# Attention with a quantised layer behind it: softmax sums turned and added on VectorE, and a last pair without the predicated copy

## Chip, cores and metric

One core of a Trainium2 chip runs the whole program. The metric is device time in microseconds of one execution; the median of several is given. The profile is of one execution of its own.

## What is computed

Per row of 128 features, 2048 rows, 16 heads of 64, all in float32:

```python
x = x + attention(layernorm(x), Wq, Wk, Wv, Wo, bo)   # causal, softmax over keys
x = x + ffn(layernorm(x))
# ffn: a quantised product
scale = maximum(act_scale, 1e-5)
x_int = clip(round(x / scale), -127, 127)
x_dq  = nan_to_num(x_int * scale, nan=0, posinf=1e4, neginf=-1e4)
out   = x_dq @ (ternary_weight - 1).T + bias
```

## The kernel before

Everything stays in SBUF. The 16 heads are taken as 8 pairs (heads A and B), the 2048 queries as 4 blocks of 512, the keys as 16 tiles of 128. A **unit** is one key tile against one query block (`UNIT`; causal, so the blocks have 4, 8, 12 and 16 units, 40 in a pair). A **step** s does on every engine what belongs to unit s; all five queues are written out by hand in the order of `all_steps`, and tied by semaphores that only count up.

A unit goes through five places. TensorE makes the transposed logits of both heads (`scores`, L765 and L768) in one of two PSUM pairs; ScalarE takes exp into one of five `probs` buffers (`exp`, L938); GpSimd masks the diagonal tiles (`mask_diagonal`, L1356); TensorE multiplies with the values two steps later (`values`, L786), on even steps for two units at once; GpSimd adds the probabilities up over the units in `acc[b % 2]` (`add_up`, L1374 to L1381). In blocks 2 and 3 (`SHARED`) GpSimd adds head A and VectorE head B (`add_up_shared`, L1106 and L1110). The first add of a block is the one at its second unit (j == 1).

Ahead of the units run the **items**: logits in the other orientation, two per step, 22 units ahead, for the running row maximum. TensorE writes item k in `max_ps[k % 2]` (`item`, L749), where it waits until item k-2 is reduced; VectorE reduces it (L1079, L1084, L1085).

**Events** are the rest, at fixed steps of `EVENTS`: projections of keys, queries and values for the next pair (`k`, `q`, `v`), `shift`, `out`, and `sum`. They share one PSUM bank, `misc`, so each waits until the one before it has been taken out. For `k` and `q` ScalarE copies the high part to `stage` (L884) and VectorE subtracts it in the next step (L1006).

`sum` is the end of a block's softmax: TensorE multiplies both halves of `acc` with a matrix of ones (L691, L692), so that `misc` holds the column sums on all partitions of a head; in the next step VectorE turns that 128x512 in 32x32 blocks (`turn_sums`, L1054), takes 16 reciprocals (`invert_sums`), turns them back over 32 columns each (`spread_sums`, L1062) and divides (`divide`, L1070). It comes at step 6 for block 0, 14 for block 1, 26 for block 2, and at step 2 of the next pair for block 3.

In the **last pair** the tables `LAST_EVENTS`, `LAST_WORK` and `LAST_HELP` put the second layer norm and the quantised product between the units. Block 3 has no `sum` there: `end_sums` (L800, L807) adds up row sums by products of 128 columns with one column of ones, over the accumulator and over the last two units' probabilities. `heads` (L669) then multiplies with the output weights. Per block of four tiles VectorE measures (`measure_again`), inverts, ScalarE and VectorE normalise, `round_off` adds the rounding constant; `clip` makes the dequantised number in five operations, with a ScalarE `probe` for what is not a number and a predicated copy into a cleared buffer (`clear_quant`); TensorE transposes it (`qturn`, L725), ScalarE copies, TensorE multiplies (`prod`, L730), VectorE adds, SyncE sends it out.

## Time and profile before

| | us |
|---|---|
| median of 3 runs | 876.07 (875.12 to 878.71) |
| the profiled execution | 875.25 |
| its span, first to last instruction | 873.5 |
| mean granted TensorE clock in it | 0.984 |
| TensorE busy | 839.9 |
| VectorE busy | 715.2 |
| GpSimd busy | 497.4 |
| ScalarE busy | 388.6 |

A row of the timeline gives the start and the length in microseconds, the engine (PE is TensorE, DVE VectorE, ACT ScalarE, POOL GpSimd), the line, the operation, what it writes and reads, how many instructions are merged in the row, and in brackets how long the engine stood idle before it and what ended that. A float32 product is two passes, so two MATMUL instructions.

### The profile page before, as it was taken

Reading aid. Unit: us, or ns where it says so; the run is one execution under the profiler, and the core shown is the slowest. Engines: PE = TensorE matmul, PEld = TensorE weight load, DVE = VectorE, ACT = ScalarE, POOL = GpSimd, SP = SyncE. Lnnn points to the kernel's source line nnn. Section 1 sums busy time; section 2 is a strip of 40 time slices with the busy share of each in tenths; the row PEclk is TensorE's granted clock in tenths of the full one; section 3 lists DMA queues with packets and bytes.
Section 4 is the critical chain, followed back from the end, with each engine's and each line's share of the span. In section 5 each row is a group of like instructions: output and inputs, shape, how many; then the busy total and the mean of one; then the engine's idle time right before and its main releaser. Section 6 shows DMA issues by size and latency. Waiting matters only on the chain.

```text
span 873.5 us, 13103 instructions
## 1 busy us (share of the span) xinstructions
PE 839.9 (96%) x3957; PEld 503.5 (58%) x3957; DVE 715.2 (82%) x1706; ACT 388.6 (44%) x568; POOL 497.4 (57%) x472
## 2 busy tenths in 40 slices
PE   4898999999999999999999999999999999999984
PEld 3555555666556555656665665656655565555544
DVE  6877989787886989778887789878887789868895
ACT  4544344445434434444443434444434444336662
POOL 5755547654566456665467546674466554765650
PEclk9999999999999999999999999999999999999995
DMA  3213351233304341243302342052212334020000
GB/s 88 49 26 79 75 156 33 58 84 76 70 14 102 92 113 38 53 102 73 74 13 68 85 102 89 13 129 63 68 29 60 90 73 121 23 64 1 13 12 25
DMA packets 40264, 56.71 MB, mean 65 GB/s; under 512 B 6913, under 2 KB 17153, under 8 KB 39681
## 3 DMA queue, kind: packets, MB, share of 16 engines
q1 hardware_dynamic: 40192, 55.86, 26.3%
q8 instruction: 32, 0.52, 0.3%
q14 instruction: 40, 0.32, 0.1%
HBM read 4.33 MB, written 1.05 MB: 6 GB/s over the span
## 4 chain that ended last, share of the span: by engine, by line
PE 87%; DVE 5%; POOL 4%; issue 2%; ACT 1%; DMA 0%; POOLq 0%; DVEq 0%; ACTq 0%
PE o_ps L786 27%; PE max L749 17%; PE st L765 14%; PE st L768 14%; PE misc L714 3%; POOL acc L1381 3%; PE misc L691 3%; PE misc L642 2%; PE misc L644 2%; PE misc L643 2%; PE misc L655 1%; PE misc L657 1%; PE misc L656 1%; DVE part_max L1079 1%; POOL probs L1356 1%
## 5 line engine op out<-in xcount | busy, mean ns | idle before, releaser
L1381 POOL TENSOR_TENSOR acc<-acc,probs 128x512 f32<-128x512 f32 (+2 forms) x254 | 337.4, 1328 | 196.0 <-ACT probs L938 181.5
L938 ACT ACTIVATE probs<-st 128x1024 f32<-128x1024 f32 (+1 forms) x320 | 281.2, 896 | 363.2 <-PE st L768 359.1
L1079 DVE TENSOR_REDUCE part_max<-max 128x1 f32<-128x512 f32 x384 | 253.8, 682 | 48.1 <-PE max L749 45.6
L786 PE MATMUL o_ps<-probs,v 128*64 128x512 f32 (+3 forms) x1280 | 271.2, 542 | 3.5 <-POOL probs L1356 2.9
L1110 DVE TENSOR_TENSOR acc<-acc,probs 128x512 f32<-128x512 f32 (+2 forms) x190 | 165.7, 872 | 1.9 <-POOL probs L1356 0.9
L786 PEld LDWEIGHTS o_ps<-probs,v 128*64 128x64 f32 x1280 | 76.6, 136 | 130.3 <-issue 87.1
L1377 POOL TENSOR_TENSOR acc<-probs 128x512 f32<-128x512 f32 (+2 forms) x32 | 54.5, 1704 | 89.1 <-ACT probs L938 89.1
L1356 POOL TENSOR_SCALAR_AFFINE_SELECT probs<-probs 128x256 f32<-128x256 f32 x128 | 62.0, 484 | 51.7 <-ACT probs L938 51.6
L1084 DVE TENSOR_REDUCE part_max<-max 128x1 f32<-128x256 f32 (+1 forms) x188 | 76.6, 407 | 9.5 <-PE max L749 9.0
L1085 DVE CUSTOM_DVE_ANT_0 junk<-max,mask_qk 128x128 f32<-128x128 f32 x252 | 70.1, 278 | 4.6 <-PE max L749 4.5
L1006 DVE TENSOR_TENSOR stage<-misc,stage 128x512 fp32r<-128x512 f32 x56 | 38.6, 690 | 41.8 <-ACT stage L884 41.3
L765 PE MATMUL st<-qx_1a,kx_1a 128*128 128x512 f32 (+2 forms) x160 | 60.3, 377 | 0.0
L765 PE MATMUL st<-qx_0a,kx_0a 128*128 128x512 f32 (+2 forms) x160 | 59.1, 370 | 0.0
L765 PE MATMUL st<-qx_1b,kx_1b 128*128 128x512 f32 (+2 forms) x160 | 58.4, 365 | 0.0
L765 PE MATMUL st<-qx_0b,kx_0b 128*128 128x512 f32 (+2 forms) x160 | 58.3, 364 | 0.0
L749 PE MATMUL max<-kx_0a,qx_0a 128*128 128x512 f32 (+2 forms) x158 | 54.2, 419 | 3.5 <-DVE part_max L1079 2.7
L749 PE MATMUL max<-kx_1a,qx_1a 128*128 128x512 f32 (+2 forms) x160 | 54.0, 416 | 0.0
L749 PE MATMUL max<-kx_0b,qx_0b 128*128 128x512 f32 (+2 forms) x158 | 51.4, 401 | 0.7 <-DVE part_max L1079 0.3
L749 PE MATMUL max<-kx_1b,qx_1b 128*128 128x512 f32 (+2 forms) x160 | 51.0, 400 | 0.0
L749 PEld LDWEIGHTS max<-kx_1b,qx_1b 128*128 128x128 f32 x160 | 27.4, 188 | 28.0 <-issue 11.7
L749 PEld LDWEIGHTS max<-kx_0a,qx_0a 128*128 128x128 f32 x158 | 28.0, 193 | 25.7 <-issue 12.9
L1054 DVE STREAM_TRANSPOSE recip<-misc 128x512 f32<-128x512 f32 x31 | 22.2, 716 | 24.2 <-PE misc L692 24.2
(198 smaller groups left out, 1276.4 us busy)
## 6 DMA issues: line engine op xcount, KB each, us to landing
kx_1a<-stage SPq DMA_DIRECT2D x32, 128.0 KB, 2.3
kx_1b<-stage SPq DMA_DIRECT2D x32, 128.0 KB, 2.3
qx_1a<-stage SPq DMA_DIRECT2D x32, 128.0 KB, 2.3
qx_1b<-stage SPq DMA_DIRECT2D x32, 128.0 KB, 2.3
v<-xn SPq DMA_DIRECT2D x4, 1024.0 KB, 4.7
kx_0a<-stage SPq DMA_DIRECT2D x24, 128.0 KB, 2.3
kx_0b<-stage SPq DMA_DIRECT2D x24, 128.0 KB, 2.3
qx_0a<-stage SPq DMA_DIRECT2D x24, 128.0 KB, 2.3
```

The source lines that it names most:

```text
L749: pe.matmul(to[:, 0:w], qx[pair.parity][h][:, BLOCK * b + P * r:BLOCK * b + P * (r + 1)], kx[pair.parity][h][:, BLOCK * ch:BLOCK * ch + w] ...
L765: pe.matmul(to[:, c0:BLOCK], kx[pair.parity][h][:, keys], qx[pair.parity][h][:, BLOCK * b + c0:BLOCK * (b + 1)], start=True, stop=False, s ...
L768: mm = pe.matmul(to[:, c0:BLOCK], ky[pair.parity][h][:, keys], qy[b % 2][h][:, c0:BLOCK], start=False, stop=True, skip_group_check=True)
L786: mm = pe.matmul(o_ps[HEAD * h:HEAD * (h + 1), c0:BLOCK], v_sb[pair.parity][:, j, HEAD * h:HEAD * (h + 1)], probs[u % RING][:, h, c0:BLOCK ...
L938: act.activation(probs[u % RING][:, :, c0:BLOCK], st_ps[u % 2][:, :, c0:BLOCK], ACT.Exp, scale=SCALE).then_inc(probs_done, 1)
L1079: dve.tensor_reduce(part_max[:, b, row, ch:ch + 1], logits[:, :], AX.X, ALU.max).then_inc(max_taken, 1)
L1084: dve.tensor_reduce(part_max[:, b, row, b:b + 1], logits[:, 0:P * r], AX.X, ALU.max)
L1085: dve.tensor_tensor_reduce(out=junk[row % 2][:, :], in0=logits[:, P * r:P * (r + 1)], in1=mask_qk[:, :], scale=1.0, scalar=LOWEST, op0=ALU ...
L1110: dve.tensor_tensor(to[:, c0:BLOCK], to[:, c0:BLOCK], probs[u % RING][:, B, c0:BLOCK], ALU.add).then_inc(acc_shared, 1)
L1356: pool.affine_select(out=tile, in_=tile, compare_op=ALU.is_ge, fill=0.0, base=0, pattern=[[0, 2], [1, P]], channel_multiplier=-1).then_inc ...
L1377: pool.tensor_tensor(to[:, :, c0:BLOCK], probs[(u - 1) % RING][:, heads, c0:BLOCK], probs[u % RING][:, heads, c0:BLOCK], ALU.add).then_inc ...
L1381: pool.tensor_tensor(to[:, :, c0:BLOCK], to[:, :, c0:BLOCK], probs[u % RING][:, heads, c0:BLOCK], ALU.add).then_inc(acc_pool, 1)
```

## The change

The sums. One step ahead of the `sum` event VectorE turns the whole accumulator (128x1024) in 32x32 blocks into the other accumulator buffer and adds up 32 columns each (`turn_acc`, `fold`). What is left are 16 columns per head in which each partition holds the sum over one group of 32 rows; TensorE adds the four row groups with `same_row`, a matrix that has a one wherever two partitions are equal modulo 32, and `misc` then holds the 16 columns that `invert_sums` needs. `turn_sums` and its buffer go. Because the other accumulator is overwritten, the first add of each block, on GpSimd and on VectorE, waits for the fold of the block before it.

The last pair. The dequantised number is made as the sum of two parts, above and below zero, in three operations; TensorE transposes by multiplying both parts with the identity into one accumulation. The probe, the memsets and the predicated copy go. The last block's `qturn`, `prod` and output go in halves, the second halves through other PSUM banks. The last two units are added up by GpSimd alone, both heads, after the last mask, and `end_sums` runs over the accumulator only. Some work moves by a step; the bias of block 2 moves behind the clip of block 3; the table for Sqrt is loaded ahead at step 41.

```diff
-LAST_ADDED = PER_BLOCK * BLOCKS - 3
+LAST_BY_VECTOR = PER_BLOCK * BLOCKS - 3
...
-    29: ("round", 1), 31: ("measure", 2), 32: ("clip", 1), 35: ("invert", 2), 37: ("round", 2), 39: ("clip", 2),
-    43: ("measure", 3), 45: ("bias", 2), 46: ("invert", 3), 47: ("round", 3), 48: ("clip", 3),
+    29: ("round", 1), 31: ("measure", 2), 32: ("clip", 1), 35: ("invert", 2), 38: ("round", 2), 39: ("clip", 2),
+    43: ("measure", 3), 46: ("invert", 3), 47: ("round", 3), 48: ("clip", 3),
...
-    20: ("normalise", 0), 23: ("probe", 0), 28: ("normalise", 1), 30: ("probe", 1), 36: ("normalise", 2),
-    38: ("probe", 2), 46: ("normalise", 3), 47: ("probe", 3),
+    20: ("normalise", 0), 28: ("normalise", 1), 37: ("normalise", 2), 41: ("root set", 3), 46: ("normalise", 3),
...
+        def ended_two_before(now, u):
+            for b in range(BLOCKS):
+                if u == (UNIT0[b] + PER_BLOCK * (b + 1) + 1) % UNITS:
+                    of = now if b < BLOCKS - 1 else now + -1
+                    return [(of, b)] if of.exists and not (of.is_last and b == BLOCKS - 1) else []
+            return []
+
+        def fold(eng, pair, b):
+            wait(eng, acc_turned, pair.count(BLOCKS, b + 1))
+            wait(eng, filled["sum"], pair.count(BLOCKS, b))
+            eng.tensor_reduce(folded[:, :, :], acc[(b + 1) % 2].rearrange("p h (s c) -> p h s c", c=32), AX.X, ALU.add
+                              ).then_inc(fold_done, 1)
...
                 elif kind == "sum":
-                    acc_ready(pe, pair, arg)
-                    pe.matmul(misc[0:HEAD, :], ones[:, :], acc[arg % 2][:, A, :], start=True, stop=True)
-                    pe.matmul(misc[HEAD:P, :], ones[:, :], acc[arg % 2][:, B, :], start=True, stop=True
-                              ).then_inc(filled["sum"], 1)
+                    wait(pe, fold_done, pair.count(BLOCKS, arg + 1))
+                    for h in (A, B):
+                        mm = pe.matmul(misc[HEAD * h:HEAD * (h + 1), 0:BLOCK // 32], same_row[:, :], folded[:, h, :],
+                                       start=True, stop=True)
+                    mm.then_inc(filled["sum"], 1)
...
                 elif kind == "qturn":
-                    pe.wait_ge(quant_done, arg + 1)
-                    for r in range(PER_BLOCK):
-                        mm = pe.transpose(last_bank(kind, arg)[:, P * r:P * (r + 1)], quant[arg % 2][:, P * r:P * (r + 1)], ident[:, :])
-                    mm.then_inc(filled[kind], 1)
+                    pe.wait_ge(quant_done, 2 * arg + 1)
+                    for to, at in last_banks(kind, arg):
+                        for c in range(at.start, at.stop, P):
+                            pe.matmul(to[:, c:c + P], above[arg % 2][:, c:c + P], ident[:, :], start=(c == at.start),
+                                      stop=False, skip_group_check=True)
+                    pe.wait_ge(quant_done, 2 * arg + 2)
+                    for to, at in last_banks(kind, arg):
+                        for c in range(at.start, at.stop, P):
+                            mm = pe.matmul(to[:, c:c + P], below[arg % 2][:, c:c + P], ident[:, :], start=False,
+                                           stop=True, skip_group_check=True)
+                        mm.then_inc(filled[kind], 1)
...
+            def end_sums(pair):
+                b = BLOCKS - 1
+                pe.wait_ge(probs_done, UNITS * PAIRS - 1)
+                for r in range(PER_BLOCK):
+                    acc_ready_to(pe, pair, max(LAST_BY_VECTOR, PER_BLOCK * b + r))
                     for h in (A, B):
                         mm = pe.matmul(st_ps[0][:, 0, PER_BLOCK * h + r:PER_BLOCK * h + r + 1],
+                                       acc[b % 2][:, h, P * r:P * (r + 1)], ones[:, 0:1], start=True, stop=True,
+                                       skip_group_check=True)
+                mm.then_inc(filled["sums"], 1)
...
-                            if of.is_last and v >= UNITS - 2:
-                                end_sums(of, v - (UNITS - 2))
+                            if of.is_last and v == UNITS - 1:
+                                end_sums(of)
...
-            def turn_sums(pair, b):
+            def turn_acc(pair, b):
+                acc_ready(dve, pair, b)
+                dve.transpose(acc[(b + 1) % 2].rearrange("p h n -> p (h n)"), acc[b % 2].rearrange("p h n -> p (h n)")
+                              ).then_inc(acc_turned, 1)
+
+            def invert_sums(pair, b):
                 wait(dve, filled["sum"], pair.count(BLOCKS, b + 1))
-                dve.transpose(recip[:, :], misc[:, :]).then_inc(drained["sum"], 1)
...
-                dve.reciprocal(rec[:, :], recip[:, 0:BLOCK:32]).then_inc(rec_done, 1)
+                dve.reciprocal(rec[:, :], misc[:, 0:BLOCK // 32]).then_inc(rec_done, 1)
...
-                    wait(dve, filled["sum"], pair.count(BLOCKS, b - 1))
+                    wait(dve, fold_done, pair.count(BLOCKS, b))
...
-                link(dve.tensor_scalar(clipped[:, :], xq, ROUND, QB, ALU.subtract, ALU.min))
-                link(dve.tensor_scalar(clipped[:, :], clipped[:, :], -QB, scale_used[:, :], ALU.max, ALU.mult))
-                link(dve.tensor_scalar(clipped[:, :], clipped[:, :], 1e4, -1e4, ALU.min, ALU.max))
-                number = unclipped[:, :].bitcast(I32)
-                dve.wait_ge(probe_done, b + 1)
-                link(dve.tensor_tensor(number, unclipped[:, :], unclipped[:, :], ALU.is_equal))
-                dve.copy_predicated(quant[b % 2][:, :], number, clipped[:, :]).then_inc(quant_done, 1)
+                link(dve.tensor_scalar(unclipped[:, :], xq, ROUND, scale_used[:, :], ALU.subtract, ALU.mult))
...
+                dve.tensor_scalar(above[b % 2][:, :], unclipped[:, :], 0.0, top[:, :], ALU.max, ALU.min
+                                  ).then_inc(quant_done, 1)
+                dve.tensor_scalar(below[b % 2][:, :], unclipped[:, :], 0.0, bottom[:, :], ALU.min, ALU.max
+                                  ).then_inc(quant_done, 1)
+                dve.wait_ge(quant_done, 2 * b + 2)
+                if b == BLOCKS - 1:
+                    add_bias(BLOCKS - 2)
                 if b != BLOCKS - 2:
                     add_bias(b)
...
+            dve.wait_ge(consts, 1)
+            for n in range(2):
+                dve.tensor_reduce(same_row[:, 32 * n:32 * (n + 1)], ident.rearrange("p (g c) -> p c g", c=32), AX.X,
+                                  ALU.add)
...
-                for b in sums:
-                    turn_sums(*b)
                 for k in items[:1]:
                     item(*k)
...
                 for b in sums:
                     spread_sums(*b)
+                for of, b in ended_two_before(now, u):
+                    turn_acc(of, b)
+                    fold(dve, of, b)
                 unit(now, u)
...
-                heads = slice(A, B) if is_shared(pair, b) else slice(A, B + 1)
+                heads = slice(A, B) if is_shared(pair, b) and not ends_all(pair, u) else slice(A, B + 1)
+                if ends_all(pair, u):
+                    wait(pool, acc_shared, shared_count(pair, b, LAST_BY_VECTOR))
                 to = acc[b % 2][:, heads, :]
                 if j == 1:
-                    wait(pool, filled["sum"], pair.count(BLOCKS, b - 1))
+                    wait(pool, fold_done, pair.count(BLOCKS, b))
...
                     mask_diagonal(now, u)
-                    add_up(now, u)
+                    if ends_all(now, u):
+                        if u == UNITS - 1:
+                            add_up(now, u - 1)
+                            add_up(now, u)
+                    else:
+                        add_up(now, u)
```

## Rows read from the trace of the kernel before

**Rows 1.** The page, parts 1 and 2: busy shares; granted TensorE clock by slice.

```profile
PE 839.9 (96%) x3957; PEld 503.5 (58%) x3957; DVE 715.2 (82%) x1706; ACT 388.6 (44%) x568; POOL 497.4 (57%) x472
...
PEclk9999999999999999999999999999999999999995
```

**Rows 2.** Windows, blocks 0 and 3 of pair 4: length, PE, PEld, DVE, ACT, POOL busy, clock.

```profile
453.00:461.80 8.80, 8.80 (x52) 5.64 (x51) 6.40 (x17) 3.85 (x7) 5.69 (x9) 1.00 0.14 32
...
513.70:552.50 38.80, 38.80 (x176) 22.24 (x175) 34.86 (x79) 16.52 (x21) 22.80 (x21) 1.00 0.27 75
```

**Rows 3.** Timeline of block 0 of pair 5, one engine after the other.

```profile
556.69 0.19 DVE L1092 TENSOR_REDUCE row_max<-part_max 128x8 f32<-128x32 f32 x1
...
557.71 0.61 POOL L1374 TENSOR_TENSOR acc<-probs,ones 128x256 f32<-128x256 f32 x1
...
561.79 0.41 POOL L1356 TENSOR_SCALAR_AFFINE_SELECT probs<-probs 128x256 f32<-128x256 f32 x1
...
558.73 0.59 PE L691 MATMUL misc<-acc,ones 128*64 128x512 f32 x1
...
559.69 0.62 PE L749 MATMUL max<-kx_1a,qx_1a 128*128 128x512 f32 x2
...
562.10 0.87 PE L786 MATMUL o_ps<-probs,v 128*64 128x256 f32 x8
```

**Rows 4.** Timeline of the last pair and the end, one engine after the other.

```profile
821.43 1.16 PE L730 MATMUL max<-twT,v 128*128 128x128 f32 x8
...
849.85 1.95 PE L800 MATMUL st<-ones,acc 128*128 128x1 f32 x16
...
853.88 1.43 PE L669 MATMUL st<-wo,o_raw 64*128 64x128 f32 x9
...
818.11 0.60 PE L725 MATMUL max<-ident,v 128*128 128x128 f32 x4
...
847.01 0.44 POOL L1356 TENSOR_SCALAR_AFFINE_SELECT probs<-probs 128x256 f32<-128x256 f32 x1 [3.89 <-ACT probs L938]
...
859.56 0.63 DVE L1219 TENSOR_TENSOR x_sb<-x_sb,fbias_sb 128x512 f32<-128x512 f32 x1
```

**Rows 5.** Groups of VectorE by shape: count, busy us, mean ns, idle before and its releaser.

```profile
L1079 DVE TENSOR_REDUCE part_max<-max 128x1 f32<-128x512 f32 x384 | 253.8, 682 | 48.1 <-PE max L749 45.6
L1110 DVE TENSOR_TENSOR acc<-acc,probs 128x512 f32<-128x512 f32 x144 | 139.4, 968 | 0.6 <-POOL probs L1356 0.3
...
L1054 DVE STREAM_TRANSPOSE recip<-misc 128x512 f32<-128x512 f32 x31 | 22.2, 716 | 24.2 <-PE misc L692 24.2
...
L1084 DVE TENSOR_REDUCE part_max<-max 128x1 f32<-128x128 f32 x64 | 17.6, 276 | 0.0
...
L1207 DVE TENSOR_SCALAR v<-v 128x512 f32<-128x512 f32 x4 | 1.7, 427 | 0.1
```

**Rows 6.** Timeline of VectorE at three other places (pair 4: blocks 0, 1, 3).

```profile
458.23 1.29 DVE L1079 TENSOR_REDUCE part_max<-max 128x1 f32<-128x512 f32 x2 [0.90 <-PE max L749]
...
468.10 0.69 DVE L1006 TENSOR_TENSOR stage<-misc,stage 128x512 fp32r<-128x512 f32 x1 [1.16 <-ACT stage L884]
...
519.35 0.69 DVE L1006 TENSOR_TENSOR stage<-misc,stage 128x512 fp32r<-128x512 f32 x1 [1.52 <-ACT stage L884]
```

**Rows 7.** Timeline at the beginning of block 2 of pair 4, VectorE, then TensorE.

```profile
488.26 0.08 DVE L1085 DVE_READ_ACCUMULATOR2_ANT part_max<- 128x1 f32 x1
489.48 0.69 DVE L1006 TENSOR_TENSOR stage<-misc,stage 128x512 fp32r<-128x512 f32 x1 [1.13 <-ACT stage L884]
...
491.28 1.20 DVE L1106 TENSOR_TENSOR acc<-probs 128x512 f32<-128x512 f32 x1
...
495.22 0.67 DVE L1110 TENSOR_TENSOR acc<-acc,probs 128x512 f32<-128x512 f32 x1
...
496.40 1.28 DVE L1079 TENSOR_REDUCE part_max<-max 128x1 f32<-128x512 f32 x2
...
497.40 0.83 PE L749 MATMUL max<-kx_0b,qx_0b 128*128 128x512 f32 x2
```

More of the change, by code:

```diff
@@ L342, in build @@
         pool_chain = sem("pool_chain")
-        unclipped, clipped, quant_even, quantT = (
+        unclipped, above_even, below_even, quantT = (
             v_sb[0].rearrange("p t c -> p (t c)")[:, BLOCK * n:BLOCK * (n + 1)] for n in range(4))
-        quant = [quant_even, w_raw.rearrange("p n c -> p (n c)")]
+        above = [above_even, w_raw.rearrange("p n c -> p (n c)")]
+        below = [below_even, yT[:, 0:BLOCK]]
         ACC_POOL = [PER_BLOCK * (b + 1) - 1 for b in range(BLOCKS)]
@@ L371, in head_banks, with ends_all @@
                     (o_ps, B, (2, 3)))
-        def added_up(pair, u):
+        def ends_all(pair, u):
             b, j = UNIT[u]
-            return j > 0 and not (pair.is_last and b == BLOCKS - 1 and j > LAST_ADDED)
+            return pair.is_last and b == BLOCKS - 1 and j > LAST_BY_VECTOR
         def acc_ready_to(eng, pair, j):
-            wait(eng, acc_shared, shared_count(pair, BLOCKS - 1, j))
+            wait(eng, acc_shared, shared_count(pair, BLOCKS - 1, min(j, LAST_BY_VECTOR)))
             wait(eng, acc_pool, pair.count(ACC_POOL_PAIR, ACC_POOL0[BLOCKS - 1] + j))
+        def ended_two_before(now, u):
[9 more added lines that the diff above has]
+                              ).then_inc(fold_done, 1)
         def wait_probs(eng, pair, u):
@@ L470, in last_bank, with last_banks @@
             return max_ps[("qturn", "prod").index(kind)]
+        def last_banks(kind, arg):
+            if arg < BLOCKS - 1:
+                return [(last_bank(kind, arg), slice(0, BLOCK))]
+            second = {"qturn": st_ps[0][:, 0, :], "prod": st_ps[1][:, 0, :]}[kind]
+            return [(last_bank(kind, arg), slice(0, BLOCK // 2)), (second, slice(BLOCK // 2, BLOCK))]
         def spare(e):
@@ L920, in help_normalise @@
                 ins.then_inc(xn_helped, 1)
-            def probe(b):
-                act.wait_ge(round_done, b + 1)
-                wait(act, quant_done, b or None)
-                ts = slice(PER_BLOCK * b, PER_BLOCK * (b + 1))
-                act.activation(unclipped[:, :], xn[:, ts, :].rearrange("p t d -> p (t d)"), ACT.Identity,
-                               bias=unround[:, :], scale=scale_used[:, :]).then_inc(probe_done, 1)
             def exp(pair, u):
@@ L989, in step @@
                         help_normalise(b)
-                    elif work == "probe":
-                        probe(b)
+                    elif work == "root set":
+                        act.activation(warm[:, :], eps[:, :], ACT.Sqrt)
                 for kind, of, arg in events_at(pair, s):
@@ L1044, in event @@
                     ts = slice(PER_BLOCK * arg, PER_BLOCK * (arg + 1))
-                    dve.wait_ge(filled["prod"], arg + 1)
-                    dve.tensor_tensor(xn[:, ts, :], last_bank(kind, arg).rearrange("p (t d) -> p t d", d=DIM), x_sb[:, ts, :],
-                                      ALU.add).then_inc(drained["prod"], 1)
-            def turn_sums(pair, b):
+                    for n, (bank_of, at) in enumerate(last_banks(kind, arg)):
+                        part = slice(ts.start + at.start // P, ts.start + at.stop // P)
+                        dve.wait_ge(filled["prod"], arg + n + 1)
+                        dve.tensor_tensor(xn[:, part, :], bank_of[:, at].rearrange("p (t d) -> p t d", d=DIM),
+                                          x_sb[:, part, :], ALU.add).then_inc(drained["prod"], 1)
+            def turn_acc(pair, b):
[3 more added lines that the diff above has]
+            def invert_sums(pair, b):
                 wait(dve, filled["sum"], pair.count(BLOCKS, b + 1))
-                dve.transpose(recip[:, :], misc[:, :]).then_inc(drained["sum"], 1)
-            def invert_sums(pair, b):
-                wait(dve, drained["sum"], pair.count(BLOCKS, b + 1))
-                dve.reciprocal(rec[:, :], recip[:, 0:BLOCK:32]).then_inc(rec_done, 1)
+                dve.reciprocal(rec[:, :], misc[:, 0:BLOCK // 32]).then_inc(rec_done, 1)
             def spread_sums(pair, b):
@@ L1097, in add_up_shared @@
                 b, j = UNIT[u]
-                if not added_up(pair, u):
+                if j == 0 or ends_all(pair, u):
                     return
@@ L1251, in _ @@
                 elif e[0] == "end" and e[1] == "sum":
-                    for part in (turn_sums, invert_sums, spread_sums, divide):
+                    for part in (invert_sums, spread_sums, divide):
                         part(Pair(0), e[2])
@@ L1296, in step @@
                         clip(b)
-                    elif work == "bias":
-                        add_bias(b)
             all_steps(step)
@@ L1361, in add_up @@
                 b, j = UNIT[u]
-                if not added_up(pair, u):
+                if j == 0:
                     return
```

72 lines of the change are left out of this document (29 added, 43 removed).

## Prediction

> **What bounds the kernel now.** I read the page's busy shares first: TensorE is busy 839.9 us of 873.5, VectorE 715.2, GpSimd 497.4 [rows 1]. One average hides where it is tight, so next I read the windows by query block. Inside a pair TensorE is busy without a gap in every block, and VectorE is at 6.40 of 8.80 us in block 0 and at 34.86 of 38.80 us in block 3 [rows 2]. TensorE sets the time, with VectorE close behind in blocks 2 and 3. They are tied: logits for the running maximum (items) go through two PSUM banks, and TensorE can't write item k before VectorE has reduced item k-2. So VectorE may be late by two items at most; after that each 0.1 us of lateness is 0.1 us of TensorE. Third I read the timelines around the places where softmax sums are made.
>
> **The sums, TensorE's side.** Removed: per sum four 512-column passes, two by two beside each other. From the first to the next item they take 0.95-0.96 us (558.73 to 559.69 [rows 3]). Added: four 16-column passes on 64-column weights. No such pass is in the trace. Upper bound: the 128x1 passes at the end of the kernel, 0.12 us each (16 in 1.95 us [rows 4]), so 0.47 us; lower bound: half of that, because the two heads write different halves of the bank and could run beside each other as now. I take 0.3. Saved: 0.65 us (0.48 to 0.7) for each of 31 sums, 20 us if nothing else waits.
>
> **The sums, VectorE's side.** Removed: the turn of the sums, 716 ns; its 24.2 us of idle time ahead go too, but those were only waits for TensorE [rows 5]. Added: a turn of 128x1024 in SBUF and a sum over 1024 elements. For the second, the reductions of 128 and 512 elements take 276 and 682 ns [rows 5], so 1.06 ns per element and about 0.14 fixed: 1.22 us. For the turn only the 512-element one is there (716 ns): with the same fixed part it grows to 1.25 us, doubled as it stands to 1.43; were it to run at two elements per cycle, as the SBUF-to-SBUF scalar operation does (427 ns for 512 [rows 5]), 0.7. I take 1.25, since the two reduction lengths measure what a further element costs on this engine. With one wait between the two, VectorE's queue is held for T = 2.4 us per sum (1.8 to 2.65).
>
> VectorE: DVE Perf Modes in the Trainium skill (section on perf-mode tiers) counts a reduction as never faster than one element per cycle and advises restructuring one on a hot path; that speaks against this change, and the slope of our reductions agrees. By its 0.96 GHz the two 1024-element operations would be an estimated 2.1 us plus fixed parts, which is T as above.
>
> The turn stands one step ahead of TensorE's sum, behind that step's two items; behind it on VectorE are the next stage subtraction, the next two items, and the first shared add. Two kinds of waiters are new: TensorE (the next items, and the small sum itself), and GpSimd, whose first add of the next block now waits for the sum because the turn writes into that block's accumulator. I walk the four places (0.1 us from an event to the engine that waits).
>
> *Block 3's sum, in block 0 of the next pair, odd pairs.* VectorE is through with its items and the row maximum at 556.88; turn and sum end at 559.35. TensorE, ready at 558.73, waits until 559.45 and ends the sum at 559.75. The second item of the next step waits for VectorE's second reduction, which now begins only at 559.25 and is through at 560.5. TensorE is 0.65 late. Worse is GpSimd: its first two adds run from 557.71, now from 559.45, 1.74 later; behind them are the mask, an add and the mask that ends at 562.20 now, all in a row without slack, so that mask ends at 563.95 and the value product that needs it, at 562.5 in the merged row from 562.10, waits until then [rows 3]. Loss 1.45 us. In even pairs the steps are longer and VectorE idles 0.90 us [rows 6]; the same walk leaves no loss at the items and 0.64 at the mask.
>
> *Block 0's sum.* VectorE has an idle 1.16 us waiting for ScalarE's stage copy [rows 6], so 1.24 of T remain. The items lose what the sum saved, but for 0.15; GpSimd starts block 1 late by 1.7 us and has only 1.4 idle in it, 0.25 is passed on by its masks. Loss 0.1.
>
> *Block 1's sum (even pairs).* Items end at 488.34, the idle 1.13 us [rows 7] is covered, the subtraction starts at 490.72 instead of 489.48. TensorE's sum is not held, its next two items are, and still 0.15 are gained. But VectorE's first shared add then starts at 492.55 instead of 491.28 and collides with a GpSimd add that was itself put off (both used together: 968 ns on average for the add that takes 0.67 alone [rows 5, 7]). It ends at 494.1; less the turn of the sums, the next items' reductions start 1.05 late, at 497.45 instead of 496.40 (0.75 without the collision). TensorE's items at 497.40, which wait for VectorE already now, come 0.95 later [rows 7]. In odd pairs a value projection of 0.8 us lies between and leaves 0.35.
>
> *Block 2's sum.* The idle time is 1.52 us [rows 6]; a lateness of 0.6 to 0.8 stays behind the shared add. 0.8 lost in even pairs, 0.15 in odd ones.
>
> Sum: four odd and three even block 0s, 4 x 1.45 + 3 x 0.64 = 7.7; block 0's eight sums 0.8; block 1's 4 x 0.95 + 4 x 0.35 = 5.2; block 2's 4 x 0.8 + 3 x 0.15 = 3.7, and 0.3 in the last pair, where no items are left. **17.7 us lost**, the 20 us saved on TensorE already in it: it meets them as waiting. T decides: 0.1 us of T is about 2.2 us of the sum.
>
> **The last pair.** (a) The transpose of the clipped block was 4 passes, 0.60 us; it becomes two accumulating products of 8 passes each, like the one at 821.43 with 8 passes in 1.16 [rows 4]: plus 1.7 us for blocks 0 and 1, which lie in TensorE's queue; minus 0.7, a wait of block 1's transpose for the clip, because five VectorE operations, a memset and ScalarE's probe become three operations. Net +2.7. (b) The ScalarE normalisation of block 2 is put behind one more exponential; the wait of 3.89 us that GpSimd's mask has for that exponential [rows 4] shrinks, and the last two units' adds go to GpSimd behind all masks. The last masks come 1.9 us earlier, the last value product is through at 848.4 and 8 of the sums' passes at 849.35 (0.12 each); GpSimd's two adds of 512 and 256 elements (0.61 for 256 [rows 3], so 1.9 together) end at 849.75, and the last passes at 850.3. Now the sums, 28 passes, end at 853.9 (the first head product [rows 4]). Minus 3.65. (c) In the final chain the bias add (0.63 us [rows 4]) no longer lies ahead of the inversion: minus 0.7. (d) The final clip is 1.9 us shorter to its last operation, but the granted clock of the last slice is 0.5 (1.2 GHz; TensorE waits there for the clip) [rows 1], and 16 transposing passes, at twice the 0.145 us of [rows 4] less their overlap some 0.26 each, stand where there were 4; with the halves overlapping copy and product it comes out even: 0. The Sqrt table load at step 41 lies where ScalarE has nothing queued: 0, or 1.3 if it comes late. Net -1.7.
>
> The two reductions at the start are of 128 elements, four together, and wait for the identity; VectorE idles until the input arrives: 0.
>
> So 875.25 (span 873.5 and 1.75 around it) + 17.7 - 1.7 = 891.2 for that execution. The median of the runs, 876.07, is 0.8 above it; I forecast **891.5**.
>
> **The rivals.** *Faster: VectorE's lateness is absorbed.* For it: VectorE idles 158 us of the span, and the stage subtractions of [rows 6] wait over a microsecond each for ScalarE. If TensorE's lead at the items is larger than I read and GpSimd's lag is made good before a mask, the 20 us come through: 853.5 with the last pair; with half of them 863.5. Against it: the items at 497.40 wait for VectorE now. *No change: the turn runs two elements per cycle*, T = 1.8. The walk then gives 0.9 for odd block 0s, 0.15 for even ones, gains of 0.4 for block 0's sums and nothing for the others: 4.1 - 3.2 + 875.25 - 1.7 = 874.5, 872 to 877. The same page of the Trainium skill (section on auto-detection) lets a single-source operation between SBUF tensors take two elements per cycle where a program for it exists; the 427 ns row [rows 5] agrees for another operation, and no row before has such a turn. *Slower still: the turn takes GpSimd's port.* If turn and sum slow GpSimd's adds as the shared add does (0.67 alone, 0.97 on average), T becomes 3: 31 x 0.6 x 0.7 = 13 us more, 904; it decides from the point where turns overlap adds, and most of them lie where GpSimd idles. *That the change does not do what it says*: if the transposing accumulation waits for its halves in sequence, (d) costs 2 us; it is in the range.
>
> **Chances.** Forecast, 881 to 900: 0.52. Faster by absorbing: 0.24, of which a third lies below 864. No change: 0.18. Slower still: 0.06. The range for 8 in 10 goes from 864 to 900; the forecast's own is 881 to 900. Half a per cent is about what a measurement can tell from no change. From the cases: faster 0.25, same 0.17, slower 0.58.
>
> **What would show it.** Right: turn and sum at 1.2-1.3 us each; GpSimd's first add of a block idle on the VectorE sum; value products in block 0 idle on the mask; item loads idle on reductions longer than now; TensorE's small sums under 0.3 us. Wrong: no idle TensorE in block 0, or blocks 2 and 3 shorter than in [rows 2] by the 0.65 us.

## The result, and the profile after

| | before | after |
|---|---|---|
| median of 5 runs each | 876.44 us (875.12 to 880.07) | 882.95 us (882.43 to 883.39) |
| ratio, 95% interval | | 1.0064 (1.0036 to 1.0092) |
| span of the profiled execution | 873.5 | 880.7 |
| TensorE, VectorE busy | 839.9, 715.2 | 834.1, 755.1 |

The changed kernel is 0.64% slower, 6.5 us by the medians and 7.2 by the spans, where 15.4 were forecast. The sign was right, and the time lies near the lower end of the forecast's range (881 to 900), but the loss is less than half of the one forecast.

The groups by shape of the kernel after (as in [rows 5]: count, busy us, mean ns, idle time before it and what ended it), VectorE, TensorE, then GpSimd:

```profile
L1075 DVE STREAM_TRANSPOSE acc<-acc 128x1024 f32<-128x1024 f32 x31 | 38.4, 1239 | 0.0
L398 DVE TENSOR_REDUCE folded<-acc 128x32 f32<-128x1024 f32 x31 | 37.8, 1220 | 1.1
L1128 DVE TENSOR_TENSOR acc<-probs 128x512 f32<-128x512 f32 x16 | 18.1, 1131 | 0.1
...
L716 PE MATMUL misc<-folded,same_row 128*64 128x16 f32 x124 | 8.0, 199 | 3.2 <-DVE folded L398 2.9 <-issue 0.3
...
L1403 POOL TENSOR_TENSOR acc<-probs 128x512 f32<-128x512 f32 x16 | 20.9, 1306 | 88.4 <-DVE folded L398 88.4
```

Turn and reduction take 1.24 and 1.22 us: T is 2.46, forecast 2.4. GpSimd's first adds wait for the reduction, as forecast. Windows of block 0 and block 3 of pair 4 and of block 0 of pair 5 (columns as in [rows 2]):

```profile
457.80:466.50 8.70, 8.38 (x52) 5.58 (x51) 8.63 (x19) 3.86 (x7) 3.98 (x7) 1.00 0.13 31
520.60:558.60 38.00, 38.00 (x176) 22.25 (x176) 35.63 (x80) 16.52 (x21) 23.31 (x21) 1.00 0.28 76
558.60:567.30 8.70, 7.88 (x47) 4.94 (x46) 8.63 (x20) 3.29 (x5) 3.98 (x7) 1.00 0.13 31
```

Against [rows 2], VectorE fills block 0 (8.63 of 8.70), and TensorE now has gaps there. Block 3 says something else: it is 0.8 us shorter, without a gap. That is one of the prediction's own signs of being wrong, and the first of the step that failed.

Where the time goes is read best from starts. In the timeline I took the start of each unit's first score pass, counted it from the pair's unit 0, and subtracted the same of the kernel before. Pair 4 stands for even pairs, pair 5 for odd ones (pair 6 comes 0.3 to 0.4 later from unit 5 on, and pair 0 has no pair ahead of it); us, plus is late:

| up to unit | what lies ahead of it | forecast, pair 4 / 5 | measured, pair 4 / 5 |
|---|---|---|---|
| 3 | block 3's sum: items | 0 / 0.65 | -0.11 / 0.61 |
| 5 | block 3's sum: mask | 0.64 / 1.45 | 0.68 / 1.40 |
| 11 | block 0's sum, and masks of block 1 | 0.74 / 1.55 | 0.98 / 1.73 |
| 17 | block 1's sum | 1.69 / 1.90 | 2.02 / 2.19 |
| 39 | block 2's sum | 2.49 / 2.05 | 1.21 / 1.56 |

Block 0 of pair 5, VectorE, GpSimd and TensorE in the timeline, is as the walk had it:

```profile
562.73 0.19 DVE L1114 TENSOR_REDUCE row_max<-part_max 128x8 f32<-128x32 f32 x1
562.83 1.24 DVE L1075 STREAM_TRANSPOSE acc<-acc 128x1024 f32<-128x1024 f32 x1
564.10 1.22 DVE L398 TENSOR_REDUCE folded<-acc 128x32 f32<-128x1024 f32 x1
565.24 1.96 DVE L1101 TENSOR_REDUCE part_max<-max 128x1 f32<-128x512 f32 x3
...
565.47 0.61 POOL L1400 TENSOR_TENSOR acc<-probs,ones 128x256 f32<-128x256 f32 x1 [1.78 <-DVE folded L398]
...
565.47 0.29 PE L716 MATMUL misc<-folded,same_row 128*64 128x16 f32 x4 [0.51 <-DVE folded L398]
565.98 0.98 PE L783 MATMUL max<-kx_1a,qx_1a 128*128 128x512 f32 x2 [0.21 <-DVE part_max L1101]
```

TensorE waits 0.51 for the sum (forecast 0.7) and 0.21 for the items; GpSimd's first add stands idle 1.78 (forecast 1.74 late).

Blocks 2 and 3 differ in who comes first. VectorE's first shared add and GpSimd's adds of head A, block 2 and then block 3 of pair 4:

```profile
498.28 1.68 DVE L1128 TENSOR_TENSOR acc<-probs 128x512 f32<-128x512 f32 x1
...
498.13 1.28 POOL L1407 TENSOR_TENSOR acc<-acc,probs 128x512 f32<-128x512 f32 x1
...
528.40 0.69 DVE L1128 TENSOR_TENSOR acc<-probs 128x512 f32<-128x512 f32 x1
...
527.23 1.28 POOL L1403 TENSOR_TENSOR acc<-probs 128x512 f32<-128x512 f32 x1 [4.83 <-DVE folded L398]
528.65 1.59 POOL L1407 TENSOR_TENSOR acc<-acc,probs 128x512 f32<-128x512 f32 x1
```

In block 2 GpSimd's second add starts 0.15 us ahead, and VectorE's takes 1.68 instead of 0.69. In block 3 VectorE is 0.25 ahead, its add takes 0.69, and the lateness falls on GpSimd, which has time. That the later of the two adds waits is what the Trainium skill's page SBUF — State Buffer (section "SBUF: two separate sides") says of the port pair that both share: the one that starts first holds it for its whole instruction. The rows agree: 498.13 + 1.28 is 499.41, and VectorE's add ends 0.55 after that, a little less than its own 0.69.

In block 3 of the kernel before it was the other way round. VectorE's first add and GpSimd's second there, pair 4, and then the group of VectorE's first shared adds before:

```profile
520.76 1.57 DVE L1106 TENSOR_TENSOR acc<-probs 128x512 f32<-128x512 f32 x1
...
520.51 1.27 POOL L1381 TENSOR_TENSOR acc<-acc,probs 128x512 f32<-128x512 f32 x1 [0.30 <-ACT probs L938]
```
```profile
L1106 DVE TENSOR_TENSOR acc<-probs 128x512 f32<-128x512 f32 x16 | 21.7, 1354 | 0.0
```

So VectorE's first shared add was already lengthened before the change, to 1.57 in block 3 and 1.20 in block 2 [rows 7]. Counted from the first score pass of block 3 (513.70 before, 520.55 after) it starts at 7.85 instead of 7.06, which is 0.8 late, and ends at 8.54 instead of 8.62.

### The profile page after: what moved, and what is told of

It is laid out like the page before. It is cut to its first block, busy times and chain, and to the rows that moved or that the text cites. A ratio compares the mean times of both kernels' runs of the same rounds, so it can differ in the third digit from the quotient of the medians.

```text
span 880.7 us, 13244 instructions
## 1 busy us (share of the span) xinstructions
PE 834.1 (95%) x3993; PEld 506.7 (58%) x3993; DVE 755.1 (86%) x1729; ACT 386.7 (44%) x566; POOL 500.2 (57%) x474
## 4 chain that ended last, share of the span: by engine, by line
PE 61%; DVE 18%; POOL 11%; issue 6%; ACT 1%; POOLq 0%; DVEq 0%; ACTq 0%
PE o_ps L820 19%; PE max L783 11%; PE st L799 9%; PE st L802 9%; POOL acc L1407 7%; DVE part_max L1101 5%; PE misc L739 3%; DVE acc L1075 3%; DVE folded L398 3%; POOL acc L1403 3%; POOL probs L1380 2%; DVE part_max L1106 1%; PE misc L668 1%; DVE acc L1132 1%; PE misc L681 1%
## 5 line engine op out<-in xcount | busy, mean ns | idle before, releaser
L1407 POOL TENSOR_TENSOR acc<-acc,probs 128x512 f32<-128x512 f32 (+5 forms) x256 | 340.5, 1330 | 161.1 <-ACT probs L956 143.3
L1132 DVE TENSOR_TENSOR acc<-acc,probs 128x512 f32<-128x512 f32 (+2 forms) x190 | 162.3, 854 | 2.2 <-POOL probs L1380 1.6
L783 PE MATMUL max<-kx_0b,qx_0b 128*128 128x512 f32 (+2 forms) x158 | 54.6, 410 | 5.7 <-DVE part_max L1101 3.6
L783 PE MATMUL max<-kx_1a,qx_1a 128*128 128x512 f32 (+2 forms) x160 | 56.0, 420 | 2.2 <-DVE part_max L1101 1.1
L783 PE MATMUL max<-kx_1b,qx_1b 128*128 128x512 f32 (+2 forms) x160 | 53.5, 407 | 1.3 <-DVE part_max L1101 0.2
L783 PEld LDWEIGHTS max<-kx_0b,qx_0b 128*128 128x128 f32 x158 | 27.9, 188 | 29.0 <-DVE part_max L1101 15.8
```

The lines of the kernel that those rows point to most:

```text
L783: pe.matmul(to[:, 0:w], qx[pair.parity][h][:, BLOCK * b + P * r:BLOCK * b + P * (r + 1)], kx[pair.parity][h][:, BLOCK * ch:BLOCK * ch + w] ...
L1132: dve.tensor_tensor(to[:, c0:BLOCK], to[:, c0:BLOCK], probs[u % RING][:, B, c0:BLOCK], ALU.add).then_inc(acc_shared, 1)
L1407: pool.tensor_tensor(to[:, :, c0:BLOCK], to[:, :, c0:BLOCK], probs[u % RING][:, heads, c0:BLOCK], ALU.add).then_inc(acc_pool, 1)
```

## Experiments

All times are medians; ratios are against the kernel before on the same chip, whose median there was 878 to 880 us.

**The sums alone, the last pair alone.** The kernel before with only those parts of the diff that concern the sums, and the changed kernel with these undone:

```diff
-                for b in sums:
-                    turn_sums(*b)
...
+                for of, b in ended_two_before(now, u):
+                    turn_acc(of, b)
+                    fold(dve, of, b)
```

> The kernel before with the new softmax sums alone; the last pair's code stays as it was before. By the prediction's walk the main loop loses 17.7 us: about 893 us. By the step table of the changed kernel's trace (+11.9 us up to block 3 of the last pair, and a gain behind it) the sums cost about 11 to 12 us: about 888 us. If the sums were free and the last pair had made the loss: about 876 us.

> The changed kernel with the softmax sums of before: only the changed last pair. By the prediction -1.7 us: about 874.5 us. By the trace of the changed kernel, where 4.7 us come back from block 3 of the last pair on, -4 to -5 us: about 872 us. If the last pair had made the loss: about 883 us.

The sums: 891.68, ratio 1.0138 (1.0116 to 1.0160), 12 us more by the ratio, 13 by the medians; forecast 17.7. The last pair: 870.91, 0.9903 (0.9885 to 0.9921), 7 us less by the medians, 8.5 by the ratio and 5.3 by the spans (868.2); forecast 1.7. So both halves of the sum were too pessimistic. The two ratios multiply to 1.0040, which lies in the interval of the changed kernel.

**The turn in place.** The accumulator is turned within itself, so no first add waits for the sum of the block before it.

```diff
-                dve.transpose(acc[(b + 1) % 2].rearrange("p h n -> p (h n)"), acc[b % 2].rearrange("p h n -> p (h n)")
+                dve.transpose(acc[b % 2].rearrange("p h n -> p (h n)"), acc[b % 2].rearrange("p h n -> p (h n)")
...
-                    wait(pool, fold_done, pair.count(BLOCKS, b))
+                    wait(pool, fold_done, pair.count(BLOCKS, b - 1))
```

The reduction reads `acc[b % 2]`, and VectorE's first add gets the same `b - 1`.

> The changed kernel, but the accumulator is turned in place, so that no first add of GpSimd or VectorE has to wait for the sum of the block before it; turn and sum keep their durations and their place in VectorE's queue. If GpSimd's late first adds carry the loss (steps at units 5 and 11, 0.8 + 0.56 us per pair, and the collision at unit 17 that comes of the late add, up to 1.3 us in even and 0.7 in odd pairs): 9 to 18 us less than the changed kernel, 865 to 874 us. If VectorE's lateness at the items alone carries it, with T = 2.46 us as before: no change, 883 us.

867.13, ratio 0.9859 (0.9839 to 0.9880): 16 us less than the changed kernel by the medians, 18 by the ratios, and faster than the kernel before. By shape, GpSimd and VectorE of this run:

```profile
L1403 POOL TENSOR_TENSOR acc<-probs 128x512 f32<-128x512 f32 x16 | 20.6, 1287 | 61.9 <-ACT probs L956 61.9
...
L1128 DVE TENSOR_TENSOR acc<-probs 128x512 f32<-128x512 f32 x16 | 11.6, 723 | 0.0
```

GpSimd waits for ScalarE again, as in the kernel before, and VectorE's first shared add takes 723 ns (1131 after, 1354 before). GpSimd's wait for the reduction carried the loss; turn and reduction are as long as in the changed kernel and where they were. VectorE is still late at these adds, but GpSimd's second add is over by then or nearly so. That this is part of why the kernel is faster than the one before is likely, and not tested by itself.

**Who is first.** In block 3 of the changed kernel VectorE is made to come second; in block 2 it is made to come first.

```diff
                 if j == 1:
                     wait(dve, fold_done, pair.count(BLOCKS, b))
+                    if b == BLOCKS - 1:
+                        wait(dve, acc_pool, pair.count(ACC_POOL_PAIR, ACC_POOL0[b] + 2))
```
```diff
+                    if b == 2 and j == 2:
+                        wait(pool, acc_shared, shared_count(pair, b, 1))
```

> The changed kernel, but in block 3 VectorE's first shared add waits for GpSimd's second add, the order in which the prediction's walk had them meet. If this order is what the prediction had wrong in its step on block 2's sum (0.8 and 0.15 us lost forecast, 0.7 us gained instead): 1.5 us more per even pair and 0.85 per odd one, 4 x 1.5 + 3 x 0.85 = about 8.5 us more, about 891 us. If VectorE has slack there anyway: no change, 883 us.

> The changed kernel, but in block 2 GpSimd's second add waits for VectorE's first shared add, so that VectorE's add is not slowed. The prediction's walk of block 1's sum put 0.3 us of its loss in even pairs on this collision; the step table of the changed kernel has 1.3 us (even) and 0.7 us (odd) there. If the collision is the larger part of these: 0.3 to 0.9 us per pair, 3 to 6 us less than the changed kernel, 877 to 880 us. If GpSimd, put off further, passes the time on to its masks: no change or up to 5 us more, 883 to 888 us.

VectorE second in block 3: 893.68, ratio 1.0167 (1.0143 to 1.0190), 9 us more than the changed kernel by the ratios and 11 by the medians, where 8.5 were expected. The new lateness stands between units 27 and 29. Its row, pair 4:

```profile
536.77 0.69 DVE L1130 TENSOR_TENSOR acc<-probs 128x512 f32<-128x512 f32 x1 [1.58 <-POOL acc L1409]
```

VectorE first in block 2: 875.90, ratio 0.9962 (0.9948 to 0.9976), 9 us less by the ratios and 7 by the medians. Its adds, VectorE then GpSimd, pair 4:

```profile
494.16 0.68 DVE L1128 TENSOR_TENSOR acc<-probs 128x512 f32<-128x512 f32 x1
...
495.01 1.29 POOL L1409 TENSOR_TENSOR acc<-acc,probs 128x512 f32<-128x512 f32 x1 [1.15 <-DVE acc L1128]
```

That gains more than the 3 to 6 expected, and the masks came no later: the value products wait for them 9.1 us in all, 9.3 in the changed kernel. One wait put on GpSimd takes away what the changed kernel had lost.

**T longer and shorter.** The reduction made twice in the changed kernel; in the kernel with the turn in place, the reduction over 128 elements only.

```diff
+            eng.tensor_reduce(again[:, :, :], acc[(b + 1) % 2].rearrange("p h (s c) -> p h s c", c=32), AX.X, ALU.add)
```
```diff
-            eng.tensor_reduce(folded[:, :, :], acc[b % 2].rearrange("p h (s c) -> p h s c", c=32), AX.X, ALU.add
+            eng.tensor_reduce(folded[:, :, 0:2], acc[b % 2][:, :, 0:64].rearrange("p h (s c) -> p h s c", c=32), AX.X, ALU.add
```

> The changed kernel with the summing reduction made twice, so that VectorE's queue is held for 1.22 us more per sum (T = 3.68 us). The prediction's walk says that 0.1 us of T is 2.2 us of time: 12.2 x 2.2 = 27 us more, about 910 us. If VectorE has slack left at block 2's sum (0.7 us, as the step table shows) and only three of four sums pay in full: 24 x 1.22 = 29 less what idle time is left, 15 to 22 us more, 898 to 905 us. If GpSimd's wait is all that costs and it has slack at two of four places: 31 x 0.6 = about 18 us or less.

> The changed kernel with the turn in place, and the reduction over 128 of the 1024 elements only (0.28 us instead of 1.22), so that VectorE's queue is held for 1.52 us instead of 2.46 us per sum; the other sums are left out, so the divisors are not the reference's. If VectorE's lateness at the items still costs with the turn in place (0.6 us at block 3's sum in odd pairs, 0.4 of the 0.7 us that TensorE saves at blocks 0 and 1): 4 x 0.7 + 16 x 0.4 = about 9 us less than with the turn in place, 858 us. If the rest is TensorE's own work and its order: no change, 867 us.

Twice: 921.99, ratio 1.0486 (1.0471 to 1.0501), 37 us more than the changed kernel by the ratios. That is 1.19 per sum for 1.22 more of T: on average every sum pays almost in full (in pair 4 1.07 to 1.14 at each of the four places, table below), 0.1 us of T is 3.0 us, not 2.2, and all three theories were short. Shorter: 850.25, ratio 0.9673 (0.9658 to 0.9689), 16 us less than with the turn in place; about 9 were expected at most. This run leaves out most of each sum, so it is a measurement and no kernel to use. In it pair 4 gains 0.78 at block 3's sum and 3.35 with all four (table below), so TensorE saves about 0.8 per sum; the forecast had 0.65 and at most 0.7.

**The two operations apart.** With the turn in place, the reduction one step later; then the turn one step earlier instead; then the same, with turn and reduction together again in the last pair.

```diff
                 for of, b in ended_two_before(now, u):
                     turn_acc(of, b)
+                for of, b in ended_two_before(now, u - 1):
                     fold(dve, of, b)
```
```diff
                 for of, b in ended_two_before(now, u):
-                    turn_acc(of, b)
                     fold(dve, of, b)
                 unit(now, u)
+                for of, b in ended_two_before(now, u + 1):
+                    turn_acc(of, b)
```
```diff
+                early = not now.is_last or u < 2
...
+                    if not early:
+                        turn_acc(of, b)
...
+                for of, b in ended_two_before(now, u + 1) if early else ():
```

> The changed kernel with the turn in place (as the run before), and the summing reduction one step later than the turn, so that VectorE's queue is held for 1.24 and 1.22 us in two places instead of for 2.46 us in one. If what is left of the loss is VectorE's lateness at the items (0.6 us at block 3's sum in odd pairs, and 0.4 of the 0.7 us that TensorE saves per sum not coming through at blocks 0 and 1): 4 x 0.6 + 16 x 0.4 = up to 9 us less than with the turn in place alone, about 858 to 863 us. If the delayed reduction only moves the lateness behind the next step's items: no change against the turn in place, 867 us.

> The changed kernel with the turn in place, and the turn at the end of the step before, so that VectorE is held for 1.24 and 1.22 us in two steps, and TensorE's small sum is not later than the items of its step (in the run with the reduction a step later it waited 1.55 us for the reduction in pair 5). If half of the hold at a time is covered by VectorE's idle time: up to 9 us less than with the turn in place, 858 to 863 us. If the turn now waits for GpSimd's last add of the block, or holds up the items just the same: 867 us or more, up to 31 x 0.4 = 12 us more.

> The run with the turn one step earlier, but in the last pair, whose steps have no projections, turn and reduction stand together again as in the run with the turn in place (there the earlier turn cost 2.3 us at unit 39 of the last pair, 1.91 against -0.41). If what the split gained in the main loop and lost in the last pair are separate: 2.3 us less than with the earlier turn everywhere, about 862 us. If the gain in the main loop is as small as the medians say (1.8 us against the turn in place): 863 to 865 us.

The reduction later: 880.22, ratio 1.0010 (1.0000 to 1.0020), 13 us more than with the turn in place. I had overlooked that TensorE's sum stays where it is. The reduction now lies behind that step's items, and TensorE waits for it in pair 5:

```profile
567.92 0.29 PE L716 MATMUL misc<-folded,same_row 128*64 128x16 f32 x4 [1.55 <-DVE folded L398]
```

The turn earlier: 864.98, 0.9839 (0.9815 to 0.9863), not told apart from the turn in place. The starts show why: up to unit 39 the main loop gains (-2.35 in pair 4 and -1.44 in pair 5, against -1.59 and -0.65 in place) and the last pair loses (1.91 against -0.41). Most of that loss stands between its units 26 and 27. At block 2's sum there the whole clip of block 0 now lies between turn and reduction, and TensorE waits for the reduction:

```profile
810.60 0.29 PE L716 MATMUL misc<-folded,same_row 128*64 128x16 f32 x4 [2.98 <-DVE folded L398]
```

Earlier in the main loop only: **859.12, ratio 0.9790 (0.9759 to 0.9820)**, the fastest kernel here that adds up every sum, 24 us below the changed one. The same wait for the reduction is 0.84 there. The expectation was 2.3 us less than with the earlier turn everywhere; up to unit 39 of the last pair the starts give 2.5 (from 1.91 to -0.57). That the medians are 5.9 apart is in part luck: the profiled executions also differ by 1.2 us ahead of pair 0 and by 1.3 in it, where the granted clock differed (last section).

The starts of these runs, as in the table above, pair 4 / pair 5:

| up to unit | turn in place | VectorE second in block 3 | VectorE first in block 2 | reduction twice | reduction shorter | earlier in the main loop |
|---|---|---|---|---|---|---|
| 3 | -0.12 / 0.60 | -0.11 / 0.61 | -0.12 / 0.61 | 1.01 / 1.89 | -0.78 / -0.33 | -0.22 / 0.49 |
| 5 | -0.18 / 0.53 | 0.69 / 1.40 | 0.67 / 1.39 | 1.79 / 3.22 | -0.82 / -0.32 | -0.29 / 0.45 |
| 11 | -0.45 / 0.30 | 0.98 / 1.74 | 0.94 / 1.71 | 3.20 / 4.65 | -1.62 / -1.15 | -0.70 / 0.05 |
| 17 | -0.73 / 0.03 | 2.06 / 2.18 | 0.66 / 1.44 | 5.38 / 6.21 | -2.52 / -1.96 | -1.54 / -0.69 |
| 39 | -1.59 / -0.65 | 2.83 / 2.71 | -0.15 / 0.75 | 5.64 / 6.68 | -3.35 / -2.73 | -2.34 / -1.45 |

**The end.** Six more operations in the final clip of the changed kernel:

```diff
+                if b == BLOCKS - 1:
+                    for _ in range(6):
+                        link(dve.tensor_scalar(above[b % 2][:, :], unclipped[:, :], 0.0, top[:, :], ALU.max, ALU.min))
```

> The changed kernel with six more operations of 0.48 us on the path in the final clip, before the two that TensorE waits for, so that TensorE's wait there is about as long as in the kernel before (5.50 us). If only the chain gets longer: the stretch from the inversion to the end grows by 6 x 0.48 = 2.9 us. If the longer wait also lowers the granted clock, as in the last slice of the kernel before: the 16 transposing passes go from 0.15 to 0.27 us and the 8 products from 0.16 to 0.26, 2.5 us more, 5.4 us in all, and the granted clock of the last stretch is 0.5. The prediction's step (d) took the lower clock for the changed kernel as it stands.

887.66, ratio 1.0097 (1.0077 to 1.0117). From the inversion to the end 14.64 us instead of 10.76: 3.13 for the operations, 0.75 more. That is neither of the two expected numbers. One reason is that the clock of the changed kernel was not at its upper level throughout either; but against the last pair alone, where it was, the passes' stretch is only 1.7 longer at 0.58, where 2.5 were expected at 0.5. Windows from the first transposing pass to VectorE's last add (before the clock: busy us of the five engines) of the kernel before, of the last pair alone, of the kernel after and of this run, each in its own fence:

```profile
865.50:870.40 4.90, 3.13 (x12) 2.50 (x12) 1.90 (x3) 0.58 (x1) 0.00 (x0) 0.50 0.19 54
```
```profile
861.70:865.90 4.20, 3.15 (x24) 2.83 (x24) 3.25 (x6) 0.74 (x2) 0.00 (x0) 1.00 0.17 51
```
```profile
873.40:878.50 5.10, 4.49 (x24) 3.95 (x24) 3.19 (x6) 0.74 (x2) 0.00 (x0) 0.67 0.17 51
```
```profile
878.10:884.00 5.90, 5.33 (x24) 5.14 (x24) 3.20 (x6) 0.74 (x2) 0.00 (x0) 0.58 0.16 44
```

The stretch with the same 24 passes gets longer as the granted clock falls: 4.2, 5.1 and 5.9 us at 1.00, 0.67 and 0.58. But the clock does not follow from the wait alone. TensorE's idle time ahead of its first pass here, last pair alone, after, longer clip:

```profile
861.78 0.68 PE L732 MATMUL max<-ident,w_raw 128*128 128x128 f32 x4 [2.42 <-DVE w_raw L1201]
```
```profile
873.42 0.68 PE L751 MATMUL max<-ident,w_raw 128*128 128x128 f32 x4 [2.43 <-DVE w_raw L1222]
```
```profile
878.13 1.20 PE L751 MATMUL max<-ident,w_raw 128*128 128x128 f32 x4 [5.55 <-DVE w_raw L1225]
```

After 5.55 us idle the passes start at the lower level; after 2.4 us they start at the upper one (0.68 for four), and in one of the two executions they fall back later. And in the kernel before the clock was at its lower level (0.5) well before the 5.5 us wait for the clip, while TensorE ran row sums and head products without a gap (its last two gaps, of 2.1 and 0.2 us, end at 847.5 and 849.3):

```profile
849.80:853.00 3.20, 3.20 (x31) 2.96 (x29) 2.28 (x4) 0.00 (x0) 0.14 (x1) 1.00 0.01 3
853.00:856.30 3.30, 3.30 (x23) 3.06 (x22) 1.23 (x5) 0.58 (x1) 0.00 (x0) 0.51 0.00 0
```

What decides the level stays open.

## Why the prediction missed

**Right, within about 0.1 us:** T; block 3's sum (0.68 and 1.40 against 0.64 and 1.45, over all pairs 4 x 1.40 + 3 x 0.68 = 7.6 against 7.7); and the size of block 1's sum (unit 11 to 17: 1.04 and 0.46 against 0.95 and 0.35, over all pairs 5.5 against 5.2). That size was luck. In pair 4 the forecast was 0.3 for the collision and 0.65 lost without it. With VectorE first in block 2 the same stretch gains 0.28 and 0.27, as it does with the turn in place, so the collision is 1.3 and 0.7, more than the whole, and two errors of about 1 us each cancelled. VectorE's own lateness costs less than forecast, but not nothing: with the shorter reduction the stretch gains 0.90, 0.6 more.

**Too low: "Block 0's sum".** 0.30 and 0.33 (unit 5 to 11) against 0.1, and 1.3 in the last pair (1.39 to 2.71), where the steps have no projections and which the walk had not looked at: 3.2 against 0.8 over all pairs.

**The step that failed: "Block 2's sum".** Forecast was a loss of 0.8 in even and 0.15 in odd pairs, because "a lateness of 0.6 to 0.8 stays behind the shared add". Measured is a gain of 0.81 and 0.63 (unit 17 to 39): together 4 x 0.81 + 3 x 0.63 - 0.3 in the last pair = 4.8 us gained, where 3.7 and 0.3 in the last pair were forecast as lost. The lateness is there (0.8 ahead of the add in pair 4, 1.0 in pair 5), but it doesn't stay behind the add, because the add takes 0.69 instead of 1.57: it ends 0.08 earlier than before in pair 4 and 0.11 later in pair 5. That the lateness stays behind the add supposes an add as long as before, so the order of the kernel before, GpSimd's second add first; the forecast names no order at this place. But GpSimd's first add is itself held by the reduction until 527.23, while VectorE's second item there is a diagonal one (0.28 against 0.6 us in block 2), so VectorE reaches its add 0.25 us before GpSimd's second. Forced into the other order, block 3 lost 0.77 in pair 4 and 0.53 in pair 5 from unit 17 on, where 0.8 and 0.15 were forecast. So the order decides the sign here. The size is not quite the forecast's: the forced wait ends VectorE's add 1.67 us later than in the changed kernel, and a mere collision, as estimated from the rows of block 2 (0.55 behind the end of GpSimd's add), would have ended it 1.4 later.

**Mis-sized: the last pair.** From unit 27 of the last pair to the end the kernel gained 5.0 by the spans; forecast 1.7. (a) and (b) together gave 1.9 up to the first head product, not 0.95; there the two products cost 1.35 and 0.45 late, not 1.7 each, at units 28 and 36, 0.53 come back at unit 31 (0.7 forecast), unit 39 gains 2.2 from the mask, and the sums behind it 0.9. (c) gave 0.63, forecast 0.7. (d) is the one that failed: 0 forecast, 2.5 measured. Up to the first transposing pass the clip is 1.9 shorter, as forecast, but the passes did not give that back. From the first transposing pass to VectorE's last add it is 5.04 us against 4.73, and from there to the end of the span 2.25 against 3.20, since the last transfer carries half as much (128 KB, 1.8 us to landing, instead of 256 KB, 2.8 us), which the prediction left out. Even at 0.58 of the clock the stretch takes 5.79, only 1.1 more than before, so of the 2.5 some 0.75 (5.79 less 5.04) go to the clock, and for the rest the halves overlap more than the forecast allowed.

So the sums cost 12.2 us up to unit 27 of the last pair (7.6 + 3.2 + 5.5 - 4.8 = 11.5 of it by pairs 4, 5 and the last one) instead of 17.7, and the last pair gave 5.0 instead of 1.7: 7.2 by the spans. (The prediction's own sum, with the 0.8 to the median, comes to 892.0 and not to the 891.5 that it gives; that changes nothing here.)

**The rivals.** Absorption was not what happened, since block 0 of the next pair loses as forecast; with the turn in place and T = 1.52 it does happen almost everywhere (850.25). The turn at two elements per cycle falls with 1239 ns. The turn that takes GpSimd's port falls too. In the run with the turn in place turn and reduction overlap a GpSimd add, VectorE then GpSimd:

```profile
466.27 1.24 DVE L1075 STREAM_TRANSPOSE acc<-acc 128x1024 f32<-128x1024 f32 x1
467.54 1.22 DVE L398 TENSOR_REDUCE folded<-acc 128x32 f32<-128x1024 f32 x1
...
467.06 2.38 POOL L1403 TENSOR_TENSOR acc<-probs 128x1024 f32<-128x1024 f32 x1 [3.94 <-ACT probs L956]
469.58 2.38 POOL L1407 TENSOR_TENSOR acc<-acc,probs 128x1024 f32<-128x1024 f32 x1
```

The add beside both takes 2.38 us, as does the next one, which starts after them. And the transposing accumulation doesn't wait for its halves: at the end of the changed kernel the second part's passes start at 874.38, before the first part's end at 874.55.

## What to carry to other kernels

When a scratch result is put into a buffer that another engine fills next, the wait that this adds can decide between gain and loss: here 16 us came back with the turn in place, though turn and reduction stayed. Where two engines slow each other, read how long the operation takes at that very place before the change, not its average or its best, and walk each place anew for who starts first, down to 0.2 us: the order and not the amount of work decided 7 to 11 us here in either direction. Before an operation is moved by a step, look where the engine that consumes its result stands in its own queue, and what comes to lie between.

## What was not expected of the hardware

Whichever of VectorE's and GpSimd's two-operand adds starts first runs at its own time (0.69 and 1.28), and the other is lengthened (VectorE's to 1.68 when 0.15 behind, GpSimd's to 1.59 when 0.25 behind); turn and reduction did not lengthen an add at all: with the turn in place GpSimd's first adds beside them take 2.38 and 1.29, like the others.

The granted clock also differs between executions early on. The windows of block 1 of pair 0, turn in place and then the kernel after:

```profile
49.30:83.00 33.70, 29.64 (x124) 18.31 (x124) 25.39 (x61) 10.64 (x19) 19.05 (x14) 0.90 0.07 16
```
```profile
49.10:80.00 30.90, 26.71 (x124) 16.47 (x124) 25.20 (x61) 10.65 (x19) 19.14 (x14) 1.00 0.08 18
```

With 0.90 instead of 1.00 this stretch is 2.8 us longer. The runs with the sums alone, the reduction later, the turn earlier and the longer clip have the same; those with the reduction twice and the turn earlier in the main loop have about half of it; the last pair alone, both orders of the adds and the shorter reduction have none. What decides it is not shown. So differences of that size between kernels are read here from the starts inside a pair, not from the spans.
